# Probabilities normalised by GpSimd, a deeper attention pipeline and sliced borders in a language-model layer

**Trace summary.** One profiled execution on the slowest core, in us unless ns is written; L12 is line 12 of the kernel. 1 busy time (PEld: TensorE's weight loads), 2 busy tenths in 40 slices (PEclk: granted clock), 3 DMA queues, 4 the chain that ended last, 5 costly groups with the idle time before them and its releaser, 6 DMA issues.

```text
span 973.5 us, 17696 instructions
## 1 busy us (share of the span) xinstructions
PE 881.3 (91%) x5768; PEld 529.1 (54%) x5768; DVE 794.0 (82%) x1095; ACT 667.1 (69%) x1422; POOL 239.6 (25%) x251
## 2 busy tenths in 40 slices
PE   5689999999999999549999998999689999499998
PEld 5346666666666665324444443444234444388887
DVE  3768999999999999436666698999789999788884
ACT  2379999898999998313333488889599999333332
POOL 4543544455555332300000033333100000000000
PEclk9899999999999999869999999999989999799999
DMA  7000100010000000016766777888456665666771
GB/s 239 18 12 23 32 30 28 29 51 27 27 27 29 27 23 34 33 55 232 238 245 235 269 265 263 280 292 283 155 176 200 196 207 190 232 228 227 237 237 65
DMA packets 62128, 138.57 MB, mean 142 GB/s; under 512 B 22208, under 2 KB 33792, under 8 KB 61952
## 3 DMA queue, kind: packets, MB, share of 16 engines
q1 hardware_dynamic: 59600, 135.64, 40.9%
q0 software_dynamic: 2048, 2.10, 1.2%
q10 hardware_dynamic: 432, 0.22, 0.1%
HBM read 65.59 MB, written 68.16 MB: 137 GB/s over the span
## 4 chain that ended last, share of the span: by engine, by line
PE 34%; DMA 8%; ACT 4%; DVE 4%; issue 3%; POOL 2%; SPq 1%; DVEq 0%; POOLq 0%; ACTq 0%
PE ps_c L1538 21%; PE ps_c L1202 13%; DMA work<-gate_scratch 6%; POOL work L1296 2%; ACT work L1255 2%; ACT work L1258 2%; DVE big L1330 1%; ACT wgate_hl L1261 1%; DMA work<-level_scratch 1%; SPq L1115 1%; DVE big L1355 0%; DVE xq_hl L1399 0%; DMA work<-work 0%; DMA level_scratch<-work 0%; DVE wgate_hl L1337 0%
## 5 line engine op out<-in xcount | busy, mean ns | idle before, releaser
L1538 PE MATMUL ps_c<-xq_hl,wup_hl 128*128 (+1 forms) x1152 | 255.6, 382 | 14.8 <-ACT work L1258 8.3
L717 ACT ACTIVATE lg<-lg,row_max 128x128 f32<-128x128 f32 x512 | 198.0, 391 | 0.0
L1538 PEld LDWEIGHTS ps_c<-xq_hl,wup_hl 128*128 128x128 f16 x1152 | 111.9, 98 | 157.5 <-DVE amax L1325 11.9
L1202 PE MATMUL ps_c<-wdown_hl,work 128*128 128x256 f16 x1152 | 127.6, 275 | 7.5 <-DVE work L1406 7.5
L1538 PE MATMUL ps_c<-xq_hl,wgate_hl 128*128 (+1 forms) x576 | 127.0, 384 | 6.0 <-DVE xq_hl L1310 6.0
L1202 PEld LDWEIGHTS ps_c<-wdown_hl,work 128*128 128x128 f16 x1152 | 113.4, 99 | 21.7 <-issue 7.8
L1224 ACT COPY big<-ps_c 128x1536 f32<-128x1536 f32 x32 | 46.0, 1438 | 109.0 <-PE ps_c L1538 109.0
L1296 POOL TENSOR_SCALAR work<-work 128x1536 uint16<-128x1536 f32 x32 | 47.1, 1470 | 232.2 <-ACT work L1234 147.5
L1268 ACT CAST work<-xq_hl 128x1536 f16<-128x1536 int16 x32 | 47.1, 1472 | 81.9 <-DVE xq_hl L1399 81.9
L1538 PEld LDWEIGHTS ps_c<-xq_hl,wgate_hl 128*128 128x128 f16 x576 | 57.0, 99 | 75.9 <-DVE xq_hl L1310 6.3
L717 ACT ACTIVATION_READ_ACCUMULATOR lg<-lg,row_max 128x1 f32 x512 | 97.1, 190 | 0.0
(11 more groups left out here) (179 smaller groups left out, 1404.3 us busy)
## 6 DMA issues: line engine op xcount, KB each, us to landing
gate_scratch<-big SPq DMA_DIRECT2D x32, 768.0 KB, 3.3
work<-gate_scratch SPq DMA_DIRECT2D x32, 768.0 KB, 4.4
level_scratch<-work SPq DMA_DIRECT2D x32, 384.0 KB, 2.6
work<-level_scratch SPq DMA_DIRECT2D x32, 384.0 KB, 3.4
qu_scratch<-work SPq DMA_DIRECT2D x32, 384.0 KB, 2.5
xq_hl<-qu_scratch SPq DMA_DIRECT2D x16, 768.0 KB, 5.4
h_scratch<-big SPq DMA_DIRECT2D x16, 512.0 KB, 2.6
xq_hl<-h_scratch SPq DMA_DIRECT2D x16, 512.0 KB, 6.4
```

The source lines that it names most:

```text
L717: last = act.activation(lg[:, b, q, :], lg[:, b, q, :], ACT.Exp, bias=row_max[:, b, q:q + 1], accum_out=sums[:, b, q:q + 1])
L1202: last = pe.matmul(ps_c[b % 2][:, s // 2, s % 2 * DM:(s % 2 + 1) * DM], o_hl[:, b % 2, xh, k * GT + s * P:k * GT + (s + 1) * P], t["wdown" ...
L1538: last = pe.matmul(ps[:, f, :], w[:, wh, k, cols], xq[:, xh, k, tok], start=i == 0, stop=i == len(terms) - 1)
```

**Starting point.**

| what | before |
|---|---|
| device time, median of 3 runs (lowest to highest) | 973.87 us (972.28 to 975.23) |
| the profiled execution: time, span | 975.29 us, 973.5 us |
| TensorE busy, share of the span | 881.3 us, 91% |
| VectorE busy | 794.0 us, 82% |
| ScalarE busy | 667.1 us, 69% |
| GpSimd busy | 239.6 us, 25% |
| DMA, mean over the span | 142 GB/s |
| mean granted clock of TensorE, share of full speed | 0.967 |

**Reference program.**

```python
def act_qdq(x):                      # ACT_BITS = 16, one scale for the whole tensor
    qmax = 2.0 ** (ACT_BITS - 1) - 1.0
    scale = jnp.maximum(jnp.max(jnp.abs(x)) / qmax, 1e-12)
    return jnp.clip(jnp.round(x / scale), -qmax - 1.0, qmax) * scale

def attention(x, W_qk, W_v, W_out, b_out, conv):
    q, k = jnp.split(x @ W_qk, 2, axis=-1)
    v = x @ W_v
    ...
    dots = jnp.einsum('bhid,bhjd->bhij', q, k) * SCALE
    bias = conv[:, dist]
    attn = jax.nn.softmax(dots + bias[None], axis=-1)
    out = jnp.einsum('bhij,bhjd->bhid', attn, v)
    out = out.transpose(0, 2, 1, 3).reshape(b, n, h * dv)
    return out @ W_out + b_out

def ffn(x, w_gate, w_up, w_down):
    x = act_qdq(x)
    up = act_qdq(x @ lpbq_dequant(w_up).T)
    gate = act_qdq(x @ lpbq_dequant(w_gate).T)
    sig = fixed_qdq_u16(jax.nn.sigmoid(gate))
    gate = act_qdq(gate * sig)
    o = act_qdq(gate * up)
    return o @ lpbq_dequant(w_down).T

h = h + attention(_layernorm(h, axis=-1), ...)
h = h + ffn(_layernorm(h, axis=-1), ...)
```

**Modification.** For attention, the exponentials are multiplied by the reciprocal sums on GpSimd before they are transposed; the widening, the two transposes and the copy of the reciprocals go, and `oT` becomes a copy. Transposes, `pT`, mix, projection and residual each come one slot later, with four buffers of `lg` in place of two. The copy of the values moves from ScalarE to VectorE. GpSimd only centres `h2`; its multiplication by the inverse deviation is folded into the scaling ahead of the first feed-forward pass, which now has one instruction for each sequence. In the feed-forward part the first products wait for the high half of the input alone, the levels are loaded within the last group of the pass before, the scale of the product is spread ahead of the last third of a chunk, the first group of the down-projection goes by six slices, and the last group is finished and stored in two halves.

```diff
@@ -387,13 +387,11 @@
         xT = sb("xT", [P, 2, GT], F32)
         kT = sb("kT", [P, 2, HP, GT], F32)
         v = sb("v", [P, 2, GS, H, DV], F32)
-        lg = sb("lg", [P, 2, H, P], F32)
+        lg = sb("lg", [P, 4, H, P], F32)
         row_max = sb("row_max", [P, 2, H], F32)
         pT = sb("pT", [P, 2, H, P], F32)
         sums = sb("sums", [P, 2, H], F32)
-        inv_sum = sb("inv_sum", [P, H], F32)
-        inv_wide = sb("inv_wide", [P, 2, H * DV], F32)
-        inv_T = sb("inv_T", [P, DT * P], F32)
+        inv_sum = sb("inv_sum", [P, 2, H], F32)
         oT = sb("oT", [P, 2, DT * P], F32)
         bn2 = sb("bn2", [P, GS, 6], F32)
         mv2 = sb("mv2", [P, GS, 2], F32)
...
@@ -583,43 +578,36 @@
                     last.then_inc(scores, 1)
                 if front[0]:
                     front[0]()
+                if is_seq(n - 4):
+                    wait(pe, h2_done, n - 4)
+                    pe.matmul(ps_y[:, 0:DM], eT[half(s), (q4 + 3) % 4, s // 2 * P:(s // 2 + 1) * P],
+                              a["pt"][half(s), :], start=True, stop=False)
+                if is_seq(n - 3) or front[1]:
+                    wait(pe, p_copied, n - 2)
+                if front[1]:
+                    front[1]()
                 if is_seq(n - 3):
-                    wait(pe, h2_done, n - 3)
-                    m = (s - 3) % GS
-                    pe.matmul(ps_y[:, 0:DM], eT[half(m), q4 if s > 2 else (q4 + 3) % 4, m // 2 * P:(m // 2 + 1) * P],
-                              a["pt"][half(m), :], start=True, stop=False)
-                if is_seq(n - 2):
-                    if s == 2:
+                    if s == 3:
 
                         pe.wait_ge(front_read, before(g, V) + 1)
-                    pe.wait_ge(p_copied, n - 1)
-                    if front[1]:
-                        front[1]()
-                    wait(pe, o_normed, n - 2)
-                    mix(s % 2, par if s > 1 else 1 - par, (s - 2) % GS).then_inc(mixed, 1)
-                if is_seq(n - 3):
-                    pe.wait_ge(o_normed, n - 2)
+                    wait(pe, o_copied, n - 3)
+                    mix((s + 1) % 2, par if s > 2 else 1 - par, (s - 3) % GS).then_inc(mixed, 1)
+                if is_seq(n - 4):
+                    pe.wait_ge(o_copied, n - 3)
                     for k in range(DT):
-                        last = pe.matmul(ps_y[:, 0:DM], oT[:, (s + 1) % 2, k * P:(k + 1) * P], a["wo"][:, k, :],
+                        last = pe.matmul(ps_y[:, 0:DM], oT[:, s % 2, k * P:(k + 1) * P], a["wo"][:, k, :],
                                          start=False, stop=k == DT - 1)
                     last.then_inc(projected, 1)
                 if front[2]:
                     front[2]()
-                if is_seq(n - 1):
-                    b = (s + 1) % 2
-                    pe.wait_ge(exped, n)
+                if is_seq(n - 2):
+                    pe.wait_ge(p_normed, n - 1)
                     if s == 2 and is_seq((g + 2) * GS):
                         pe.wait_ge(z_times_e, g + 3)
-                    wait(pe, p_copied, n - 1)
                     for q in range(H):
-                        last = pe.transpose(ps_p[:, q // HP, q % HP * P:(q % HP + 1) * P], lg[:, b, q, :], t["ident32"][:, :])
+                        last = pe.transpose(ps_p[:, q // HP, q % HP * P:(q % HP + 1) * P], lg[:, (s + 2) % 4, q, :],
+                                            t["ident32"][:, :])
                     last.then_inc(p_turned, 1)
-                if is_seq(n - 2):
-                    pe.wait_ge(widened, n - 1)
-                    for k in range(DT):
-                        last = pe.transpose(ps_o[:, (DT + k) * P:(DT + k + 1) * P],
-                                            inv_wide[:, s % 2, k * P:(k + 1) * P], t["ident32"][:, :])
-                    last.then_inc(inv_turned, 1)
 
             def mix(b, vpar, vs):
 
...
@@ -686,18 +674,10 @@
                 pair = (k - K0) * 2
                 act.copy(kT[:, par, pair:pair + 2, :], ps_f[:, :, :]).then_inc(front_read, 1)
 
-            def copy_values(G, par):
-
-                wait(act, mixed, (G - 1) * GS)
-                unit(G, V)
-                act.copy(v[:, par, :, :, :].rearrange("p (a u) h d -> p u a (h d)", u=2),
-                         ps_f[:, :, :].rearrange("p u (a f) -> p u a f", f=DM)).then_inc(front_read, 1)
 
             def front_units(g, s, par, q4):
...
@@ -714,15 +694,15 @@
                     b = (s + 1) % 2
                     act.wait_ge(maxed, n)
                     for q in range(H):
-                        last = act.activation(lg[:, b, q, :], lg[:, b, q, :], ACT.Exp, bias=row_max[:, b, q:q + 1],
+                        last = act.activation(lg[:, (s + 3) % 4, q, :], lg[:, (s + 3) % 4, q, :], ACT.Exp, bias=row_max[:, b, q:q + 1],
                                               accum_out=sums[:, b, q:q + 1])
                     last.then_inc(exped, 1)
                 for unit_read in front:
                     unit_read()
-                if is_seq(n - 1):
-                    act.wait_ge(p_turned, n)
-                    wait(act, mixed, n - 2)
-                    act.copy(pT[:, b, :, :].rearrange("p (u q) j -> p u (q j)", u=2), ps_p[:, :, :]).then_inc(p_copied, 1)
+                if is_seq(n - 2):
+                    act.wait_ge(p_turned, n - 1)
+                    wait(act, mixed, n - 3)
+                    act.copy(pT[:, s % 2, :, :].rearrange("p (u q) j -> p u (q j)", u=2), ps_p[:, :, :]).then_inc(p_copied, 1)
 
             def front0():
                 copy_raw(0, 0)
...
@@ -790,18 +770,20 @@
                 pool.wait_ge(rstd2_step, G * 2 + 1)
                 pool.tensor_tensor(t["rstd"][:, bass.ts(G, GS)], var2[:, :], a["minus_half"][:, :], ALU.pow).then_inc(rstd2_step, 1)
 
-            def normalise_h2(G):
+            def centre_h2(G):
 
                 group = h2[:, bass.ts(G, GS), :]
                 mean = t["mean_var"][:, bass.ts(G, GS), 0].unsqueeze(2).to_broadcast([P, GS, DM])
-                rstd = t["rstd"][:, bass.ts(G, GS)].unsqueeze(2).to_broadcast([P, GS, DM])
+                pool.wait_ge(mv_moved, G + 1)
                 pool.wait_ge(h2_saved, (G + 1) * 16)
                 pool.sem_inc(carried, 1)
                 pool.tensor_tensor(group, group, mean, ALU.subtract).then_inc(centred, 1)
-                pool.wait_ge(centred, G + 1)
-                pool.wait_ge(rstd2_step, G * 2 + 2)
-                pool.sem_inc(carried, 1)
-                pool.tensor_tensor(group, group, rstd, ALU.mult).then_inc(normalised2, 1)
+
+            def normalise_p(n, s):
+                b4 = s % 4
+                pool.wait_ge(inverted, n + 1)
+                pool.tensor_tensor(lg[:, b4, :, :], lg[:, b4, :, :],
+                                   inv_sum[:, s % 2, :].unsqueeze(2).to_broadcast([P, H, P]), ALU.mult).then_inc(p_normed, 1)
 
             def slot(g, s, q4):
                 par = q4 % 2
@@ -814,12 +796,17 @@
                     if s == 1:
                         copy_row_numbers(g + 3, 1 - par)
                         gather(1 - par, 0)
+                    if s == 2:
                         gather(1 - par, 1)
-                    if s > 1:
-                        gather(1 - par, s)
-                if s == 3 and is_seq(n - 4):
-                    rstd_of_h2(g - 1)
-                    normalise_h2(g - 1)
+                        gather(1 - par, 2)
+                    if s == 3:
+                        gather(1 - par, 3)
+                if s == (0 if isinstance(g, int) and g >= NG else 1) and is_seq((g - 2) * GS):
+                    centre_h2(g - 2)
+                if s == 3 and is_seq((g - 2) * GS):
+                    rstd_of_h2(g - 2)
+                if is_seq(n - 1):
+                    normalise_p(n - 1, (s + 3) % 4)
 
             def front0():
                 rstd_of_h(0)
...
@@ -831,6 +818,13 @@
 
         @block.vector
         def _(dve):
+            def copy_values(G, par):
+
+                wait(dve, mixed, (G - 1) * GS)
+                dve.wait_ge(front_done, before(G, V) + 1)
+                dve.tensor_copy(v[:, par, :, :, :].rearrange("p (a u) h d -> p u a (h d)", u=2),
+                                ps_f[:, :, :].rearrange("p u (a f) -> p u a f", f=DM)).then_inc(front_read, 1)
+
             def multiply_z(G, par, ps_z):
                 dve.wait_ge(z_done, G + 1)
                 wait(dve, var1_done, G)
...
@@ -849,48 +843,43 @@
                 par = q4 % 2
                 n = g * GS + s
                 b = s % 2
-                m = (s + 1) % GS
-                if is_seq(n - 3):
-                    dve.wait_ge(inv_turned, n - 2)
-                    dve.tensor_copy(inv_T[:, :], ps_o[:, DT * P:2 * DT * P]).then_inc(inv_copied, 1)
-                    dve.wait_ge(inv_copied, n - 2)
-                    wait(dve, projected, n - 4)
-                    dve.tensor_tensor(oT[:, 1 - b, :], ps_o[:, 0:DT * P], inv_T[:, :], ALU.mult).then_inc(o_normed, 1)
```

(180 more changed lines are left out.)

42 lines of the change are left out of this document (22 added, 20 removed).

**After the run.** Faster: a run takes 1.0% less time than it did.

| what | before | after |
|---|---|---|
| device time, median of 4 runs (lowest to highest) | 974.28 us (972.28 to 975.23) | 963.68 us (961.74 to 967.49) |
| ratio, 95% interval | | 0.9899 (0.9864 to 0.9934) |
| the profiled execution: time, span | 975.29 us, 973.5 us | 961.74 us, 959.9 us |
| TensorE busy | 881.3 us, 91% | 863.4 us, 90% |
| VectorE busy | 794.0 us, 82% | 783.1 us, 82% |

A forecast was written before the change was run, and what follows sets the result against it. GpSimd was taken to bound attention, at 5.2 us a sequence while gathers last. Savings of 16 us in attention and 14 us in feed-forward gave 974 - 16 - 14 = 944 us, set to 942 for partly hidden issue gaps; range 930 to 956.

The forecast's parts named there:

- which engine sets the new pace: Attention: GpSimd's work for four sequences, issue gaps included, comes to about 20.9 us, so GpSimd becomes the bound.
- the GpSimd bound: Attention: GpSimd sets 5.2 us a sequence for 50 sequences and 5.0 us for 14, about 16 us saved.
- the work that TensorE lost: Attention: two transposes of the widened reciprocals go, 0.4 us each; by TensorE alone a sequence takes about 4.95 us.
- the end of attention: After the last sequences: the extra pipeline step and the dropped second pass over the residual cancel.
- the borders: Feed-forward part: early levels, slices at the first down-projection, early first products and split last store together save 14 us.
- The first border: Feed-forward part: store and load of levels, 3.12 + 5.59 us on the chain; loading early saves about 8 us.
- The slices at the down-projection: First down-projection: TensorE starts after a sixth of the level arithmetic, saving about 4.5 us.
- The split last store: End of the feed-forward part: splitting the last store gives 0.6 us.
- The rival named for a slower time: Attention: late GpSimd multiplication makes one waiting chain, over 5.8 us a sequence, about 985 us total; chance of slower 0.04.

**Why the prediction was wrong.**

**The main cause.** The kernel went from 974.28 to 963.68 us, not to 942 us, because attention kept its pace: 21.68 us before and 21.62 us after for a group of four sequences. The change moved a copy of 1.22 us (the values of a group) from ScalarE to VectorE, ahead of the residual and of the copy of the mixed output, for which TensorE waits. With this copy put back on ScalarE and the rest of the change kept, the kernel took 948.28 us, ratio 0.9698 to the kernel before, where the whole change has 0.9899; a group took 20.56 us, and attention gained 19.0 us where 16 had been forecast. With the copy on VectorE in the otherwise unchanged kernel the time rose by 0.6%, to 981.81 us.

**The step that failed: which engine sets the new pace.** The prediction added up GpSimd's work for four sequences, found 20.9 us, and called GpSimd the bound at 5.2 us a sequence. The pace came out worse, 5.4 us, and GpSimd was not what set it. In the trace of the changed kernel it was busy for 78.26 of 100 us. In a group with gathers (21.75 us, from the subtraction at 250.41 us to the next at 272.16 us) it waited once, 2.45 us for reciprocals, so its work needs 21.75 - 2.45 = 19.3 us, not 20.9 us. With the values on ScalarE and most of the maximum over the residual left out, a group took 20.10 us with the whole multiplication in it, and GpSimd still waited 0.48 + 0.35 us, which gives 19.3 us again. Half of the difference is the multiplication, put at 2.1 us each with its issue gap (8.4 us for four): it takes 1.9 us, and starts at once where its input is at hand (a subtraction from 250.41 us that takes 1.91 us is followed by the multiplication at 252.27 us). So GpSimd's share is 4.8 us a sequence, less than the 4.95 us forecast for TensorE. With the multiplication cut to a sixteenth, a group still took 21.31 us; the kernel took 956.12 us, so the multiplication is not free, but it is not what kept the old pace.

That the kernel with the values on ScalarE took 948.28 us, inside the range of 930 to 956 us, doesn't bear out the GpSimd bound: its group of 20.56 us is near the forecast 20.8 us, but GpSimd waited 1.32 us in it.

**The term that was missing: VectorE's order.** The prediction gave no price at all to the copy that moved. Summed by busy time it was free: VectorE lost a widening of 0.3 us and a copy of 0.4 us in every sequence and got 1.2 us back in one of four. By busy time VectorE had room, 87 of 100 us. But it runs in order, and the copy stood in one slot ahead of two results that TensorE needs at once. In that slot TensorE waited 0.28 + 0.66 us and the slot took 5.92 us; with the values on ScalarE it took 4.80 us. With the reciprocals moved ahead of the copy, GpSimd started 1.1 us sooner after its last work and TensorE's two waits stayed at 0.28 and 0.66 us, so it is the residual and the copy of the mixed output behind it that matter. The maximum over the residual, 1.2 us in another slot, acts in the same way: with the values on ScalarE and most of this maximum left out as well, the kernel took 940.87 us, beside 948.28 us.

**Right: the work that TensorE lost.** TensorE's busy time fell from 97.79 to 92.56 of 100 us. About 4.95 us a sequence was forecast for TensorE alone; with the values on ScalarE and most of the maximum left out it was full again, at 98.24 of 100 us, and a sequence took 5.03 us (20.10 / 4). In the changed kernel the freed time became waits for VectorE, 17.6 us for the copy of the mixed output in 300 us.

**Nearly right: the end of attention.** The extra pipeline step and the dropped second pass were said to cancel. The last scores come 4.1 us earlier, the first feed-forward product 1.9 us earlier, so 2.2 us were lost between: the deeper pipeline costs 2.8 us (last scores to last statistics 20.2 us before, 23.0 us after), and the rest of the way to the product gives 0.7 us back.

**Sizes that were off: the borders.** 14 us were forecast for the feed-forward part, and the two traces show 11.7 us. No other pair of traces is as far apart. From the first feed-forward product to the end the old code took 547.1 us here and 543.3 us in the trace with only the copy of the values moved; the new code took 535.4 us here and 536.7 to 539.0 us in the traces of the five other runs that have it. The feed-forward part put alone on the kernel before gained 9.3 us by the medians.

The first border was worth 5.2 us in this pair, not 8: the scale of the product was ready at 698.0 us before, and the wait for the levels behind it was 4.84 us, not the whole 3.12 + 5.59 us, since the maximum and the scale ran beside the transfers. Timeline of the kernel before:

```profile
697.79 0.21 DVE L1527 TENSOR_SCALAR k_p<-s_p_inv,s_p_unit 128x1 f32<-128x1 f32 x1
...
702.84 1.82 DVE L1355 SCALAR_TENSOR_TENSOR big<-big,k_p,work 128x1536 int16<-128x1536 int16 x1 [4.84 <-DMA work<-level_scratch]
```

In the other trace of the old code the same two transfers took 2.3 and 3.6 us instead of 3.12 and 5.59 us. There the levels were first used 272.8 us after the first product (276.4 us here); with the new code this took 271.2 us here and 271.3 to 274.9 us elsewhere. So this border is worth between about nothing and 5 us, and its forecast rested on transfers that came out long in one execution.

Another 2.4 us came in the pass behind this border, and were not foreseen. The old code took 130 us from the first use of the levels to the last scale in both of its traces, the new code 127.7 us in five of six and 129.0 us in the sixth. Windows of 700 to 720 us, before:

```profile
700.00:720.00 20.00, 12.12 (x44) 4.77 (x43) 15.72 (x14) 12.92 (x9) 0.00 (x0) 0.74 0.51 160
```

and after:

```profile
700.00:720.00 20.00, 17.68 (x81) 7.75 (x82) 18.56 (x18) 19.92 (x15) 0.00 (x0) 1.00 0.62 199
```

Before, TensorE had stood idle for 7.9 us (ahead of 709.09 us), and the clock granted in these 20 us averaged 0.74 of the full one; 36 products took 10.82 us. After, the pause was 2.4 us, the clock stayed at 1.00 (2.4 GHz), and 72 products took 15.73 us, 7.9 us for 36. Just ahead of this border, though, the full clock was this execution's luck: there 12 products took 2.75 us, and 4.2 to 5.3 us in the five other traces of the new code, in which the granted clock had fallen.

The slices at the down-projection were worth 3.0 us, not 4.5, counted from the scale until VectorE reads the first group's result. Timeline of the kernel before, where the scale began at 832.95 us:

```profile
850.90 1.28 DVE L1391 SCALAR_TENSOR_TENSOR xq_hl<-ps_c,s_y,xq_hl 128x1024 f32<-128x1024 f32 x1 [3.72 <-PE ps_c L1202]
```

and after, where it began at 823.38 us:

```profile
832.31 3.54 DVE L1450 SCALAR_TENSOR_TENSOR xq_hl<-big,k_o,xq_hl 128x1536 int16<-128x1536 int16 x2
...
837.39 0.96 DVE L1457 TENSOR_TENSOR work<-xq_hl,work 128x1536 f16<-128x1536 int16 x1 [0.67 <-ACT work L1294]
838.31 1.02 DVE L1429 SCALAR_TENSOR_TENSOR xq_hl<-ps_c,s_y,xq_hl 128x768 f32<-128x768 f32 x1
```

TensorE starts 2.2 us after the scale (825.4 to 827.6 us) instead of 6.2 us (834.96 to 841.18 us). But the arithmetic of the second group stands behind the six slices in VectorE's order: it begins at 832.31 us and ends at 838.35 us, and the second group's products start at 838.41 us. With the values on ScalarE the first group was through sooner, and TensorE stood idle for 1.10 us until this arithmetic ended. The forecast looked at the first group alone. That group took 10.7 us, with the clock granted at 0.50 from 827.6 to 833.0 us; before it took 9.7 us, and later groups take 7.9 us. The split last store gave 1.3 us, and the groups between nothing.

**The rival named for a slower time** (reciprocals, multiplication and transposes as one waiting chain) did not come about. The four buffers let the multiplication arrive well ahead of the transposes: in the trace the multiplication that starts at 261.13 us ends at 263.03 us, and its transposes start at 266.10 us.

**What to carry to other kernels.**

When work moves from one engine to another, place it on the receiving engine's program order and ask which results stand behind it and who waits for them; the share of busy time answers neither. Here a copy of 1.2 us once in four slots took back nearly all that the rest of the attention part had brought (a group takes 20.56 us without it and 21.62 us with it, after 21.68 us before), while the engine that it came from sat waiting for 1.5 us in the same slot. And a gap beside a waiting instruction isn't part of an engine's work: take the work of a queued engine from instructions that run back to back (19.3 us a group here, not 20.9). Read a stage from more than one trace before pricing it: the same transfers ahead of the same border took 8.7 us in one execution and 5.9 us in another.

**What the runs showed of the hardware.**

A VectorE copy of 8 elements per partition between two tiles of SBUF took 172 ns on average in the kernel before. In the changed kernel it took 661 to 696 ns; one of them ran from 262.44 to 263.05 us, and ended with the GpSimd multiplication that ran from 261.13 to 263.03 us. With that multiplication cut to 0.3 us it took 172 ns again. The Trainium skill, in "GPSIMD Engine Reference", section "Key points", says that GpSimd shares its SBUF interfaces with VectorE, with contention for VectorE instructions in a 2-port perf mode or with two SBUF inputs. These durations agree with a shared interface; whether the small copy runs in such a mode no run here shows. The row maximum, which has one input, did not pay: it took 1220 ns before and after.

The same copy of the values out of PSUM, 128x1024 f32, took 1215 ns on VectorE and 998 ns on ScalarE. The Trainium skill, in "Perfetto Trace Analysis", section "Optimizing Scalar/DVE Operations", gives VectorE the larger fixed cost on PSUM; the order agrees, and what part of the 217 ns is fixed no run here shows.
